# Level-0 self-attention: values stored twice per head, output projection in two fp32r passes

**Profiler page.** One profiled execution on the slowest core, in us unless ns is written; L12 is line 12 of the kernel. 1 busy time (PEld: TensorE's weight loads), 2 busy tenths in 40 slices (PEclk: granted clock), 3 DMA queues, 4 the chain that ended last, 5 costly groups with the idle time before them and its releaser, 6 DMA issues.

```text
span 3494.6 us, 92056 instructions
## 1 busy us (share of the span) xinstructions
PE 3185.2 (91%) x38710; PEld 2641.3 (76%) x38710; DVE 2200.2 (63%) x5273; ACT 1310.4 (37%) x3233; POOL 1158.8 (33%) x1787
## 2 busy tenths in 40 slices
PE   7988658988997979999999889979999999998997
PEld 5866548546985758888888767768888878887886
DVE  5757743356677147666676578864444458887567
ACT  5643201233222224444444543332222336665221
POOL 6767224122004433333333353300000035554024
PEclk9999869999998989999999999989999999998999
DMA  5620258451004332111111100023112222212000
GB/s 165 198 82 4 86 196 273 135 181 50 3 3 140 94 76 64 51 51 51 50 50 51 59 2 2 3 69 97 61 61 73 67 60 53 54 53 69 3 9 21
DMA packets 212324, 250.64 MB, mean 72 GB/s; under 512 B 17964, under 2 KB 192105, under 8 KB 208841
## 3 DMA queue, kind: packets, MB, share of 16 engines
q1 hardware_dynamic: 204424, 234.52, 21.5%
q0 software_dynamic: 7488, 10.23, 1.6%
HBM read 224.13 MB, written 20.45 MB: 70 GB/s over the span
## 4 chain that ended last, share of the span: by engine, by line
PE 73%; DVE 11%; issue 7%; POOL 4%; ACT 3%; DMA 1%; SPq 0%; DVEq 0%; POOLq 0%; ACTq 0%
PE psum L203 44%; PE psum L3803 11%; PE psum L1013 2%; PE psum L997 2%; PE psum L4077 2%; PE psum L3346 1%; PE psum L3320 1%; POOL l2a_ss L1666 1%; PE psum L4067 1%; PE psum L3243 1%; ACT g_xn L3680 1%; DVE l2x_sm L3576 1%; POOL l0a_ms L1227 1%; PE psum L636 1%; PE psum L658 1%
## 5 line engine op out<-in xcount | busy, mean ns | idle before, releaser
L267 POOL TENSOR_SCALAR g_rs<-g_mv 128x4 f32<-128x4 f32 x24 | 4.9, 203 | 778.3 <-DVE g_mv L410 777.8
L3803 PE MATMUL psum<-l2f_hhi,l2f_whi 128*128 128x512 f32 x512 | 199.2, 389 | 0.0
L3803 PE MATMUL psum<-l2f_hlo,l2f_whi 128*128 128x512 f32 x512 | 199.2, 389 | 0.0
L3803 PE MATMUL psum<-l2f_hhi,l2f_wlo 128*128 128x512 f32 x512 | 199.2, 389 | 0.0
L203 PE MATMUL psum<-l2x_kT,l2x_Qp 128*128 128x257 f32 x768 | 177.5, 380 | 1.7 <-ACT g_xn L3680 1.6
L3857 DVE CAST l2f_hhi<-l2f_tmp 128x512 fp32r<-128x512 f32 x96 | 41.0, 427 | 202.0 <-ACT l2f_tmp L3922 200.9
L203 PEld LDWEIGHTS psum<-l2x_kT,l2x_Qp 128*128 128x128 f32 x768 | 140.8, 190 | 19.9 <-issue 2.0
L3922 ACT ACTIVATE l2f_tmp<-psum,g_cols 128x512 f32<-128x512 f32 x64 | 44.2, 690 | 240.1 <-PE psum L3803 240.1
L3680 ACT ACTIVATE g_xn<-psum,l2x_sm 128x257 f32<-128x257 f32 x192 | 89.0, 473 | 90.4 <-DVE l2x_sm L3583 90.4
L4288 ACT ACTIVATE l3x_P<-psum,l3x_sm 128x257 f32<-128x257 f32 x256 | 117.9, 480 | 2.6 <-DVE l3x_sm L4195 2.5
L214 ACT ACTIVATE l2x_Pc<-psum 128x384 f32<-128x384 f32 x128 | 61.3, 494 | 150.4 <-PE psum L203 150.4
(11 more groups left out here) (911 smaller groups left out, 10576.7 us busy)
## 6 DMA issues: line engine op xcount, KB each, us to landing
l2f_raw<-L2f_h SPq DMA_DIRECT2D x64, 512.0 KB, 3.5
l0f_w<-L0f_w SPq DMA_DIRECT2D x23, 1024.0 KB
l0x_ctxT<-ctxT SPq DMA_DIRECT2D x64, 257.0 KB, 2.8
l1x_ctxT<-ctxT SPq DMA_DIRECT2D x64, 257.0 KB, 5.9
l0x_ctok<-ctx SPq DMA_DIRECT2D x64, 256.0 KB, 3.3
l1x_ctok<-ctx SPq DMA_DIRECT2D x64, 256.0 KB
l2x_cT<-ctxT SPq DMA_DIRECT2D x64, 256.0 KB, 2.8
l2x_tok<-ctx SPq DMA_DIRECT2D x128, 128.0 KB, 2.9
```

Source lines behind the costliest of these rows:

```text
L3803: t = e.matmul(z, a, b, start=c == 0 and u == 0, stop=c == 7 and u == 2)
```

**Timings so far.**

| what | value |
|---|---|
| time, median of 3 runs | 3497.11 us (3496.88 to 3499.03) |
| span of the profiled execution | 3494.6 us |
| share of the span busy: PE / PE weight load / DVE / ACT / POOL | 91% / 76% / 63% / 37% / 33% |
| level-0 self-attention in the span | about 230 to 412 us |
| memsets of the ten `v` tiles on POOL (L1219) | 5.86 us, from 236.42 us |
| ticks at 296 to 361 us | 8.12 us each, in which PE was busy 62.04 of 65 us and DVE 49.88 |
| granted PE clock, 234 to 243 / 296 to 361 / 361 to 386 / 386 to 408 us | 0.50 / 1.00 / 0.85 / 0.87 |
| starts of the last eight `oT` copies on DVE (L1099) | 361.38, 370.46, 379.56, 389.27, 393.95, 398.99, 403.15, 407.32 us |

**Reference program.**

```python
def rms_norm(x, w):
    ms = jnp.mean(x * x, axis=-1, keepdims=True)
    return x * jax.lax.rsqrt(ms + EPS) * w
...
NUM_HEADS = 16        # D = 256, Dh = 16
# y = layernorm(x); q, k, v = y @ Wq.T, y @ Wk.T, y @ Wv.T, split into 16 heads of 16
# q, k = rms_norm(q, qn_w), rms_norm(k, kn_w)
# x = x + (softmax(q k^T * 0.25) v) @ Wo.T
```

**Modification.**

- The second half of a head's slot in `v` holds the head's values again instead of zeros; the ACT copy out of PSUM writes both (512 elements for each partition instead of 256), and POOL's memsets of the ten `v` tiles are gone.
- So the attention output holds each value in two neighbouring groups of 16 partitions. ACT writes all of it, times a mask that is 0 on the first group of a pair and 1 on the second, as fp32r (`oround`). DVE then subtracts that from PSUM into `opair`: the first group holds the value rounded to fp32r, the second what the rounding left. DVE waits for ACT here; before, each copied its own half.
- The output projection takes `opair` in eight fp32r matmuls (four chunks, by the upper and the lower part of `wo`) instead of four fp32 ones.
- `wo` is loaded a second time, as `wo2`, with each head's rows twice, and a small mask is loaded. ACT and DVE form the parts of the weights ahead of their ticks.

```diff
--- before.py
+++ after.py
@@ -939,7 +939,8 @@
 
     NS = 4
 
-    def __init__(self, K, sc, hd, p, wo, scale=1.0, mask=None, mask_op=ALU.add, nulls=None, eps=0.0, biased=False, parts=False):
+    def __init__(self, K, sc, hd, p, wo, scale=1.0, mask=None, mask_op=ALU.add, nulls=None, eps=0.0, biased=False, parts=False,
+                 lower=None):
 
         self.K, self.hd, self.p, self.wo, self.scale = K, hd, p, wo, scale
         self.mask, self.mask_op, self.nulls, self.eps, self.biased = mask, mask_op, nulls, eps, biased
@@ -955,7 +956,8 @@
             lo = [K.tile(f"oTlo{k}", [128, self.nch, 128], F32R, sc) for k in range(self.n_lo)]
             self.oT = [[K.tile(f"oThi{k}", [128, self.nch, 128], F32R, sc), lo[k % self.n_lo]] for k in range(2)]
         else:
-            self.oT = [[T(f"oT{k}", [128, self.nch, 128])] for k in range(2)]
+            self.oT = [[K.tile(f"o{n}{k}", [128, self.nch, 128], F32R, sc) for n in ("round", "pair")] for k in range(2)]
+        self.lower = lower
         self.parts, self.wo_ok, self.o_hi, self.prompt = parts, None, S("oT_hi"), False
         if nulls is not None:
             self.PnT = [T(f"PnT{k}", [128, 32]) for k in range(3)]
@@ -1032,7 +1034,9 @@
                 three(e, z[:, 0:256], [([a[:, ch, :] for a in o], [a[:, ch, :] for a in self.wo]) for ch in range(nch)],
                       start=self.nulls is None).then_inc(*self.y_ps.up())
             else:
-                matmuls(e, z[:, 0:256], [(o[0][:, ch, :], self.wo[:, ch, :]) for ch in range(nch)]).then_inc(*self.y_ps.up())
+                w.wait_ge(self.wo_ok)
+                w.wait_ge(self.wo_hi_ok)
+                matmuls(e, z[:, 0:256], [(o[1][:, ch, :], a[:, ch, :]) for ch in range(nch) for a in self.wo]).then_inc(*self.y_ps.up())
 
         return {p: scores, p + 4: values, p + 5: project}
 
@@ -1096,7 +1100,8 @@
                 w.wait_ge(self.y_ps.at(i - 1))
             o = [a[:].rearrange("p c (j q) -> p c j q", j=4) for a in self.oT[i % 2]]
             if not self.parts:
-                e.tensor_copy(o[0][:, :, 2:4, :], self.o_all[:, :, 2:4, :]).then_inc(*self.o_dve.up())
+                w.wait_ge(self.o_act.at(i + 1))
+                e.tensor_tensor(o[1], self.o_all, o[0], ALU.subtract).then_inc(*self.o_dve.up())
                 return
             e.tensor_copy(o[0][:, :, 2:4, :], self.o_all[:, :, 2:4, :]).then_inc(*self.o_hi.up())
             w.wait_ge(self.o_hi.now())
@@ -1135,6 +1140,11 @@
             if i >= 2:
                 w.wait_ge(self.y_ps.at(i - 1))
             o = self.oT[i % 2][0][:].rearrange("p c (j q) -> p c j q", j=4)
+            if not self.parts:
+                if i >= 2:
+                    w.wait_ge(self.o_dve.at(i - 1))
+                e.activation(o, self.o_all, ACT.Copy, scale=self.lower).then_inc(*self.o_act.up())
+                return
             copy_act(e, o[:, :, 0:2, :], self.o_all[:, :, 0:2, :]).then_inc(*self.o_act.up())
 
         return {p + 2: power, p + 4: outT}
@@ -1150,12 +1160,16 @@
     A, S, L, xT = K.A, K.sig, K.landing, K.xT
     with ExitStack() as sc:
         T = lambda name, shape, dt=F32: K.tile(name, shape, dt, sc)
-        wqk, wv, wo = T("wqk", [128, 2, 512]), T("wv", [128, 2, 256]), T("wo", [128, 4, 256])
+        wqk, wv, wo, wo2 = T("wqk", [128, 2, 512]), T("wv", [128, 2, 256]), T("wo", [128, 4, 256]), T("wo2", [128, 4, 256])
+        whi, wlo, wup = [T("wo_" + n, [128, 4, 256], F32R) for n in ("hi", "lo", "upper")]
+        pm = T("pairmask", [128, 2])
         sq, ms = [T(f"sq{k}", [128, 512]) for k in range(2)], T("ms", [128, 3, 32])
         qk, v = [T(f"qk{k}", [128, 32, 32]) for k in range(4)], [T(f"v{k}", [128, 16, 32]) for k in range(10)]
         qT, kT = [T(f"qT{k}", [128, 4, 128]) for k in range(3)], [T(f"kT{k}", [128, 4, 128]) for k in range(3)]
-        wt, norm = L("weights"), Norm(K)
-        at = SelfAttention(K, sc, 32, 4, wo, scale=0.25)
+        wt, wo_in, w_hi, w_lo, w_up = L("weights"), L("wo_in"), S("wo_hi"), S("wo_lo"), S("wo_upper")
+        norm = Norm(K)
+        at = SelfAttention(K, sc, 32, 4, (whi, wlo), scale=0.25, lower=pm[:, 1:2])
+        at.wo_ok, at.wo_hi_ok = w_lo.at(1), w_hi.at(1)
         qk_in, v_ok, qT_ok, qk_turn, qk_ps = S("qk"), S("v"), S("qT"), S("qk_turned"), S("qk_ps")
         sq_ok, ms_ok, rs_ok, qk_ok, zero = S("qk_sq"), S("qk_ms"), S("qk_rs"), S("qk_norm"), S("qkv_zero")
         mark, pstep = {}, S("pool_step")
@@ -1170,8 +1184,11 @@
             barrier(K, w)
             load_rows(e, wt, wqk, A["L0a_qk"])
             load_rows(e, wt, wv, A["L0a_v"])
-            load_rows(e, wt, wo, A["L0a_o"])
             mark["w"] = wt.now()
+            load_rows(e, wo_in, wo, A["L0a_o"])
+            load_rows(e, wo_in, wo2, A["L0a_o2"])
+            load(e, wo_in, pm[:], A["pairmask"])
+            mark["wo"] = wo_in.now()
 
         def pe(e):
             w = K.w(e)
@@ -1215,7 +1232,7 @@
             w = K.w(e)
             norm.pool(e, w)
             barrier(K, w)
-            for k, a in enumerate(qk + v):
+            for k, a in enumerate(qk):
                 e.memset(a[:], 0.0).then_inc(*zero.up())
             own = at.pool(e, w)
 
@@ -1233,6 +1250,8 @@
             barrier(K, w)
             norm.dve(e, w)
             banks = mark["banks"]
+            w.wait_ge(w_up.at(1))
+            e.tensor_tensor(wlo[:], wo[:], wup[:], ALU.subtract).then_inc(*w_lo.up())
 
             def p1(i):
                 k = i % 2
@@ -1262,10 +1281,10 @@
                 if i >= 2:
                     w.wait_ge(ms_ok.at(i - 1))
                 e.activation(sq[i % 2][:].rearrange("p (h d) -> p h d", h=32), qk[i % 4][:, :, 0:16], ACT.Square).then_inc(*sq_ok.up())
-                w.wait_ge(zero.at(14))
                 w.wait_ge(qk_ps.at(2 * i + 2))
-                copy_act(e, v[i % 10][:, :, 0:16],
-                         banks.of(("v", i))[:, 0:256].rearrange("p (h d) -> p h d", h=16)).then_inc(*v_ok.up())
+                copy_act(e, v[i % 10][:].rearrange("p h (r d) -> p h r d", r=2),
+                         banks.of(("v", i))[:, 0:256].rearrange("p (h d) -> p h d", h=16).unsqueeze(2).to_broadcast([128, 16, 2, 16])) \
+                    .then_inc(*v_ok.up())
 
             def p2(i):
                 for m, (dst, nw) in enumerate(((qT, "L0_attn_qn_w"), (kT, "L0_attn_kn_w"))):
@@ -1274,6 +1293,9 @@
                                  scale=K.col(nw, 0)).then_inc(*qT_ok.up())
 
             w.wait_ge(L("cols").at(0))
+            w.wait_ge(mark["wo"])
+            copy_act(e, wup[:], wo[:]).then_inc(*w_up.up())
+            copy_act(e, whi[:], wo2[:]).then_inc(*w_hi.up())
             ticks(16, {0: p1, 3: p2, **at.act(e, w, banks)}, at.order)
 
         K.layer(sp, pe, pool, dve, act)
@@ -4559,6 +4581,7 @@
     L["L0a_qk"] = np.concatenate([I["L0_attn_Wq"].T, I["L0_attn_Wk"].T], axis=1)
     L["L0a_v"] = I["L0_attn_Wv"].T
     L["L0a_o"] = pad(I["L0_attn_Wo"].T.reshape(16, 16, 256)).reshape(512, 256)
+    L["L0a_o2"] = np.tile(I["L0_attn_Wo"].T.reshape(16, 1, 16, 256), (1, 2, 1, 1)).reshape(512, 256)
     L["L0f_g"] = np.pad(I["L0_ffn_Wg"], ((0, 0), (0, 24)))
     rowsof = lambda a, c, m: a.reshape(8, c, 128, m).transpose(0, 2, 1, 3).reshape(1024, c * m)
     L["L0f_w"] = np.concatenate([rowsof(I["L0_ffn_W1"], 2, 512), rowsof(I["L0_ffn_W2"], 4, 256)], 1)
```

**After the run.** Run time stayed within half a per cent, up by 0.34%.

| | before | after |
|---|---|---|
| time, median | 3498.07 us (3496.88 to 3500.05, 4 runs) | 3511.44 us (3500.53 to 3515.37, 4 runs) |
| ratio | 1 | 1.0034, 95% interval 1.0021 to 1.0047 |
| span of the profiled execution | 3494.6 us | 3498.7 us |
| mean granted PE clock, same execution | 0.955 | 0.953 |
| start of DVE's norm for the next layer (L153) | 407.66 us | 422.98 us |

The account below looks back on a forecast made before the run. The prediction took DVE to bound the opening and PE the full ticks, with DVE taking over at about 7.9 us. Its terms, -2.0 - 1.8 - 1.5 + 3.8 = -1.5 us, gave 3495.5 us, range 3489 to 3502.

Parts of the forecast that it names:

- PE bounds the full ticks: Eight full ticks of 8.12 us: PE sets their length; with the shorter projection PE needs 7.3 us.
- DVE take over at about 7.9 us: Full ticks: DVE's longer subtraction makes it the limit, so the gain is 0.23 x 8 = -1.8 us.
- The last copies: Last five copies: ACT's 0.60 and DVE's 0.69 us in sequence replace 0.42; +0.9 each, one +0.2; +3.8 us.
- The ticks between, ninth to twelfth copy: Ticks from 361 to 389 us: DVE's q and k work delays 0.8, projection returns 0.8, more at lower clock; -1.5 us.
- The opening: Opening norm, bounded by DVE: without POOL's memsets the last two groups gain about 1 us each; -2.0 us.
- The other side: All sixteen ticks: DVE waits for ACT's whole copy, PE's saving never shows; 3509.5 us; slower by over 0.2%: chance 0.07.

**Why the prediction was wrong.**

The prediction was 3495.5 us, within 3489 to 3502 and almost unchanged; the change made the kernel slower by 0.34% (ratio 1.0034, 1.0021 to 1.0047; median 3511.44 us).

**The main cause.** The masked copy on ACT and the subtraction on DVE stand one after the other in a loop that set the length of the full ticks already. (A full tick is one in which every stage of the pipeline has a tile.) The values matmuls write to the same four PSUM banks that hold the scores, so `values` waits until DVE has subtracted the maximum from them (`w.wait_ge(self.s_read.at(min(i + 5, 16)))`). The loop is: score subtraction on DVE, values on PE, copy out, DVE's remaining work of the tick. Before, the copy out was 0.42 us with both engines side by side; after, it is ACT's 0.69 us and then DVE's 0.69 us. The full tick went from 8.12 us to 9.2; sixteen times this 1.07 us would be 17 us, an estimate, since the copy stands sixteen times in the layer. With both engines copying halves again and all else kept, the tick was 8.13 us and the ratio to before 0.9984 (0.9971 to 0.9998); 1.0034 over 0.9984 is 1.0050, or 17.5 us, an estimate too, since the two ratios come from different series of runs. With only the wait of DVE for ACT put into the kernel before, the tick was 8.61 us and the time 0.17% longer (0.01 to 0.33%). The terms add up: 0.49 us for that wait, 0.31 for ACT's copy of 0.69 instead of 0.38 us, 0.27 for DVE's operation of 0.69 instead of 0.42 us, together 1.07. The Trainium skill, page "PSUM — Partial Sum Buffer", in the part on bank collisions, says that PSUM has to be guarded by bank and quadrant, not by address. The kernel's wait is such a guard, since scores and values lie in different columns of one bank; no run here shows what happens without it.

**The step that failed: "PE bounds the full ticks".** The prediction took this from PE's busy time, 62.04 of 65 us, against DVE's 49.88. It then let DVE take over at about 7.9 us, by filling its 0.54 us of idle time with the longer operation, and put the wait for ACT's copy at nothing in these ticks: -1.8 us for eight of them. But this idle time was no spare time: it was the values matmuls and the copy, which begin only when DVE's own subtraction is done. In the trace of before the order is there to read:

```profile
349.95 1.89 PE L203 MATMUL psum<-l0a_wo,l0a_oT 128*128 128x256 f32 x8
...
351.10 0.69 DVE L1070 TENSOR_TENSOR l0a_P<-psum,l0a_nm 128x512 f32<-128x512 f32 x1
...
351.94 1.28 PE L1013 MATMUL psum<-l0a_PT,l0a_v 32*32 32x32 f32 x128
...
353.26 0.42 DVE L1099 COPY l0a_oT<-psum 128x256 f32<-128x256 f32 x1 [0.54 <-PE psum L1013]
```

DVE's subtraction ends at 351.79 us, PE's projection at 351.84, and the values start at 351.94. PE's being busy up to that point hid the release. When the projection became 0.8 us shorter, with both engines copying halves, PE's idle time ahead of the values became 0.88 us, with the score subtraction as its releaser, and the tick stayed. With the fp32 projection put back into the changed kernel the tick was 9.18 us, again independent of PE. A busy PE is not a bounding PE.

**The sum over the layer, in the two profiled executions.** The first copy of the attention output came 1.16 us earlier, although ACT's copy now stands ahead of it. The first tick behind it took 0.11 us more, the seven full ticks from the second copy to the ninth 8.62 (67.75 us instead of 59.13), the next three 2.23, the last four 5.25, and DVE's last operation 0.27: together 15.3 us. Not all of it is from the two steps, as the profiled execution with both engines copying halves shows. Four of the seven full ticks took 32.5 us before, 32.5 with halves and 37.1 after: these 4.6 us are the two steps. The other three, from the fourth copy to the seventh, took 26.7 us before, 30.7 after and 30.9 with halves, so the 4 us more in them are not. What lengthens them stays open; the granted clock from 321 to 345 us was 0.86 after and with halves, and 1.00 before. By the traces, then, the two steps cost about 9 us in the layer (4.6 here and 4.5 in the last copies), and by the times of whole runs 17.5. The execution profiled after the change was 11 us faster than its kernel's median and the one with halves 5 us slower than its own, so the traces don't settle the size.

**The last copies: the mechanism right, the size too small.** The prediction put +0.9 us on four of the last five copies and +0.2 on the fifth, +3.8, because both steps come in sequence there. From the first to the last of these five copies it took 23.3 us instead of 18.1, +5.2 for four copies, 1.3 each. With both engines copying halves again it took 18.8 us at the same granted clock of 0.50, so 4.5 of the 5.2 us, 1.1 a copy, are from the masked copy and the subtraction, and 0.2 come with the lower clock and the shorter projection (over these copies it was 0.91 before). The same sequence held in all ticks, and the prediction priced it in the last ones only.

**The ticks between, ninth to twelfth copy, forecast at -1.5 us: wrong in sign.** They took 30.1 us instead of 27.9. The granted clock of the changed kernel was 0.72 from 361 to 392 us (0.83 before). With both engines copying halves again these three ticks also took 30.1 us, so this part is not from the two steps; the shorter projection or the clock behind it may be the reason, and no run separates them.

**The opening, forecast at -2.0 us: right in the trace, not found in the time.** DVE's norm of four tiles fell from 2.39 to 1.37 us once POOL stood still. With the values stored twice as the only change, the first copy came 2.3 us earlier, the layer's end in that execution did not, and the ratio was 0.9993 (0.9977 to 1.0009), which settles neither.

**The other side was named, and given too small a chance.** The prediction named "DVE waits for ACT's whole copy in all sixteen ticks and PE's saving never shows" as the way to slower, with 3509.5 us. This is what happened, and it had 0.07. That the price came so close is in part luck: it left out the longer ticks between and the clock, and the profiled execution won back 11 of its 15.3 us behind the layer.

**The lower clock is not the main cause.** The changed kernel runs the layer's last 31 us at 1.2 GHz. But the full tick was 9.19 us instead of 8.12 already between 296 and 321 us, where the granted clock was 1.00, and 0.99 before. And with both engines copying halves the profiled execution also ran 35 us near the layer's end (380 to 415) at 1.2 GHz, and the median of ten runs was slightly below before (3492.84 against 3497.15 us). The clock was lower also where PE had all its old work and the ticks were longer: over the last five copies it was 0.50 with the fp32 projection put back into the changed kernel and 0.77 with only the wait added, against 0.91 before. So the longer ticks alone are enough for a lower clock there, as less work on PE alone is with halves copied (0.50). What the clock costs inside the layer is not settled: with halves copied the layer of the profiled execution still ended 7.7 us later than before. Executions of one kernel differ by more than 10 us (3486.0 to 3507.6 for the kernel before in 26 runs), and one profile can't be set against a median within that.

**What to carry to other kernels.**

Before idle time of an engine is spent on a longer operation, follow the chain back from what ends it. If it leads to the same engine's own earlier instruction, the idle time is part of a loop, and what is put into it is added in full, as the 1.07 us a tick were here. Look for waits that come from shared PSUM banks, not from data, since they tie stages together that have no value in common. Where two engines handled halves side by side and one now needs the other's result, the cost is the whole of the first step, unless independent work of the second engine is ordered between them. Here that order alone, softmax division ahead of the subtraction, took the seven full ticks from 67.8 us to 62.9 (59.1 before the change). It gave back about 7 of the 12 us only, since in the last ticks, where there is less other work, the later subtraction made DVE wait 2.23 us for the projection.

**What the runs showed of the hardware that was not expected.**

ACT's copy of 128x512 from PSUM took 0.69 us with a column of a tile as its scale, to fp32r here and as much to fp32 for q and k in the kernel before (0.68 to 0.69), and 0.60 us as a plain copy (level 1). The granted clock of the layer's last 31 us stayed at 0.50 with the change, where it had been 0.87 before from 386 to 408 us, and the time of one unchanged kernel varied from 3486.0 to 3507.6 us between executions. A norm tile on DVE lasted about as long as the POOL memset beside it, 1.11 us beside one of 1.09 and 0.69 beside one of 0.66, and 0.40 us without.
